# A two-layer graph kernel on eight cores: one more piece of y in float32r parts, small steps moved from POOL to DVE, six norms moved from DVE to POOL, and new orders

## The chip, the cores and the metric

The kernel runs on all 8 NeuronCores of one Trainium2 chip, one batch element on each core, with no exchange between cores. The metric is the device time in microseconds of the slowest core. TensorE is called PE in the profile, VectorE DVE, ScalarE ACT, GpSimd POOL and SyncE SP.

## What is computed

For each of 8 batch elements, with x of 1024 x 256 and a sparse non-negative adjacency of 1024 x 1024, all in float32:

```python
def _L0_gnn_ref(x, a, kernel):
    t = jnp.einsum('bnm,bmf->bnf', a, x)
    out = jax.nn.relu(jnp.einsum('bnf,fd->bnd', t, kernel))
    mask = (jnp.sum((x != 0).astype(jnp.float32), axis=-1, keepdims=True) > 0).astype(jnp.float32)
    return out * mask

def _L1_gnn_ref(x, adj, W):
    deg = jnp.sum(adj, axis=-1, keepdims=True)
    agg = jnp.einsum('bij,bjf->bif', adj, x) / jnp.maximum(deg, EPS)
    cat = jnp.concatenate([x, agg], axis=2)
    return jax.nn.relu(jnp.einsum('bnf,of->bno', cat, W))

x = _layernorm(x + _L0_gnn_ref(x, adj, L0_gnn_kernel), axis=-1)
x = _layernorm(x + _L1_gnn_ref(x, adj, L1_gnn_W), axis=-1)
```

## The kernel before

**Layer 0.** y = x K is computed first (1024 x 256), then adj y. The rows are 8 tiles of 128. x transposed arrives in 4 pieces of two row tiles (xt_in), and y goes to four PSUM banks, one for each piece. Pieces 0 and 1 are plain float32 products (project_y, L255, two records of the trace for each matmul). Pieces 2 and 3 (SPLIT = 2) are three float32r products: POOL rounds the piece (xt_round, L213), DVE takes the rest (xt_split, L844), ACT and DVE do the same for K (round_k, rest_of_k), and PE adds head x head, head x rest of K (project_y_heads, L266, L270) and rest x head (project_y_rests, L276). A tile of the adjacency is then multiplied as fp16 parts: for each tile ACT sums absolute values (abs_adj, L574, the same for w in abs_w), PE sums them over partitions together with a least value (sum_magnitudes, L302 and L303), DVE makes a power of two of it (set_scale), POOL writes the scaled high part (adj_high, L193) and DVE the low part (adj_low, L729). PE adds high x high, high x low and low x high (L337, L343, L349), eight matmuls each for a row tile. Row tile 0 is done in plain float32 (aggregate_plain, L315). y itself gets such parts too: its scale (scale_of_y) comes from sums of |x| (abs_x, sum_x) and the largest magnitude of K (top_of_k, top_across, top_of_tops, row_of_top, top_everywhere L422, square_of_top), its parts from y_high on ACT and y_low on DVE. transpose_x (L391) transposes back the first two tiles of x, since x itself lands late.

The residual (add_x), the statistics (sums, variance), the root on ACT, the reciprocal (inverse_root) and the norm on POOL (norm0, L209) give x1. POOL's norm adds a negated mean, which DVE makes (negate_mean, L760). POOL also makes the units in which x is added (units, L199) and the epsilon in them (epsilon, L204).

**Layer 1.** x1 is split in two fp16 parts (x1_high on ACT, x1_low on DVE) and transposed by a DMA on SP's queue for each tile (x1t). PE projects it by the two halves of W (project_uz_high, project_uz_low), ACT and DVE take z in parts and u (take_z, z_low, take_u), and PE adds adj z in the same three products (aggregate1, L370 to L372), the last row tile in three column parts (aggregate1_last). DVE divides by the degree, adds u (divide, L820, L830), adds x1 (residual), and norms (norm1, L768). Four stores on SP write tiles 0 to 3, 4 and 5, 6, and 7 (STORES).

**What sets the order.** Every engine runs one list, written out by hand, in order; all cross-engine order is by semaphores. PE begins with 20 matmuls on zeros (WARM_UPS). SP issues k, the four pieces, adjacency tiles 0 to 3, w, tile 4, x, tiles 5 to 7, then the transposing DMAs as x1_low finishes tiles, then the stores. Three PSUM banks turn over the row tiles of layer 0, so a tile waits for add_x and keep_degree of the tile three before it. Two banks turn over project_uz, which waits for take_u and z_low of the tile two before.

Of the kernel before, what the change touches and what calls it, by code (L numbers as in the profile page):

```python
# [4 lines left out]
P = 128  # L5


def graph_layers(nc: bass.Bass, adjt: bass.AP, x: bass.AP, xt: bass.AP, k0: bass.AP, w1: bass.AP, out: bass.AP):
# [22 lines left out]
    WARM_UPS = 20  # L31
# [12 lines left out]
    with ctx:  # L44
# [15 lines left out]
        down, least, least_y = sb("down", [P, P], bf16), sb("least", [P, 1], bf16), sb("least_y", [P, 1], bf16)  # L60
        ones_row = sb("ones_row", [1, P])
        k_in, w_in = sb("k_in", [P, FT, F]), sb("w_in", [P, FT, 2 * F])
# [15 lines left out]
        u, v, pre1, res = sb("u", [P, T, F]), sb("v", [P, T, F]), sb("pre1", [P, T, F]), sb("res", [P, T, F])  # L78
# [3 lines left out]
        std, rstd, less_mean = sb("std", [P, 2, T]), sb("rstd", [P, 2, T]), sb("less_mean", [P, T])  # L82
# [20 lines left out]

        def pair(p):
            return slice(PER * p, PER * (p + 1))
# [14 lines left out]
        xt_loaded, adj_loaded, x_loaded = sems("xt_loaded", PIECES), sems("adj_loaded", T), sem("x_loaded")  # L120
        warm_ready, ident_zero, ident_ready, consts = sem("warm_ready"), sem("ident_zero"), sem("ident_ready"), sem("consts")
# [7 lines left out]
        up_ready, eps0_ready, xup_ready, inv_w_ready = sem("up_ready"), sem("eps0_ready"), sem("xup_ready"), sem("inv_w_ready")  # L129
        y_done, yh_ready, yl_ready = sem("y_done"), sem("yh_ready"), sem("yl_ready")  # L130
        adjh_ready, adjl_ready, wh_ready, wl_ready = sem("adjh_ready"), sem("adjl_ready"), sem("wh_ready"), sem("wl_ready")
        agg0_done, pre0_first, pre0_ready, less_ready, x1_ready = sem("agg0_done"), sem("pre0_first"), sem("pre0_ready"), sem("less_ready"), sem("x1_ready")
# [5 lines left out]
        agg1_done, v_ready, pre1_ready, out_ready = sem("agg1_done"), sem("v_ready"), sem("pre1_ready"), sem("out_ready")  # L138
        stats_ready, moments_ready, std_ready, rstd_ready = (sems(n, 2) for n in ("stats_ready", "moments_ready", "std_ready", "rstd_ready"))

        STORES = [(0, T // 2), (T // 2, T - 2), (T - 2, T - 1), (T - 1, T)]
# [4 lines left out]
        def _(sp):  # L146
# [3 lines left out]
            def load_adj(i):  # L150
                sp.dma_start(adj_in[:, i], adjt[i]).then_inc(adj_loaded[i], 16)
# [6 lines left out]
            sp.dma_start(w_in[:], w1).then_inc(w_loaded, 16)  # L158
# [16 lines left out]
        def _(pool):  # L175
# [8 lines left out]
            nc.gpsimd.memset(least[:], LEAST / P).then_inc(consts, 1)  # L184
# [4 lines left out]
            nc.gpsimd.memset(col(eps0, 0), LN_EPS / X1_UP ** 2).then_inc(eps0_ready, 1)  # L189

            def adj_high(i):
                pool.wait_ge(scale_ready[i], 1)
                nc.gpsimd.tensor_scalar(adj_h[:, i], adj_in[:, i], col(scale, i), 1.0, ALU.mult, ALU.mult).then_inc(adjh_ready, 1)  # L193

            def units(i):

                pool.wait_ge(ys_ready, 1)
                pool.wait_ge(scale_ready[i], 1)
                nc.gpsimd.tensor_scalar(col(up, i), col(scale, i), y_s[:], 1.0, ALU.mult, ALU.mult).then_inc(up_ready, 1)  # L199

            def epsilon(i):

                pool.wait_ge(up_ready, i)
                nc.gpsimd.tensor_scalar(col(eps0, i), col(up, i), col(up, i), LN_EPS / X1_UP ** 2, ALU.mult, ALU.mult).then_inc(eps0_ready, 1)  # L204
# [11 lines left out]
            xt_round(1)  # L216
            adj_high(1)
            units(1)
            epsilon(1)
            adj_high(2)  # L220
            units(2)
            units(3)
            adj_high(3)
            norm0(0)
            epsilon(2)
            epsilon(3)
            norm0(1)
            adj_high(4)
            units(4)
            adj_high(5)  # L230
            norm0(2)
            adj_high(6)
            units(5)
            epsilon(4)
            norm0(3)
            epsilon(5)
            units(6)
            units(7)
            adj_high(7)
            epsilon(6)  # L240
            norm0(4)
            epsilon(7)
            norm0(5)
            norm0(6)
            adj_high(0)
            norm0(7)

        @block.tensor
        def _(pe):
# [47 lines left out]
            def sum_magnitudes(c):  # L297
# [4 lines left out]
                nc.tensor.matmul(col(sum_ps, c), down[:], col(mag, c), start=True, stop=False)  # L302
                nc.tensor.matmul(col(sum_ps, c), down[:], least[:], start=False, stop=True).then_inc(sum_done[c], 1)  # L303
# [102 lines left out]
            def project_uz_low(i):  # L406
                if i == 0:
                    pe.wait_ge(wl_ready, 1)
                for k in range(FT):
                    last = nc.tensor.matmul(uz_ps[i % 2][:], x1t[:, i, 0, k], w_l[:, k], start=False, stop=(k == FT - 1))  # L410
# [7 lines left out]
            def top_everywhere():  # L418

                pe.wait_ge(consts, 8)  # L420
# [653 lines left out]
```

## Time and profile before

| | us |
|---|---|
| median of 3 runs | 76.7 (76.4 to 79.2) |
| the profiled execution | 76.84 |
| its span, slowest core (core 3) | 74.1 |
| spans of all cores | 73.1 to 74.1 |
| busy in the span: PE, DVE, ACT, POOL | 67.1, 50.9, 34.9, 25.8 |

The span runs from the first to the last instruction of a core; 2.74 us of the profiled execution lie around it. Times in the trace are counted from the start of the span. A busy PE includes the overlap of pipelined matmuls, so the time between starts says more than the length of one.

### The profile page before, as it was taken

To read this page: it belongs to the slowest core of one execution; us is meant where nothing else is said; L and a number is where in the kernel's file an instruction comes from. 1 tells how busy PE (TensorE), PEld (TensorE's weight loads), DVE (VectorE), ACT (ScalarE), POOL (GpSimd) and SP (SyncE) were. 2 spreads that over 40 slices of the span, in tenths; PEclk is the share of its full clock that TensorE was granted. 3 is DMA by queue.
4 is the path that set the end of the run, shared out by engine and by line. 5 is a ranking of instruction groups with operands and counts; after the bars stand their busy time and mean duration, and the time that the engine had idled before them with its cause. 6 is when DMAs were issued, how large, how long until landed. Compare 5 with 4: busy or idle time off the path is not lost.

```text
span 74.1 us, 1610 instructions; the slowest of 8 cores (73.1 to 74.1 us)
## 1 busy us (share of the span) xinstructions
PE 67.1 (91%) x578; PEld 53.7 (73%) x578; DVE 50.9 (69%) x161; ACT 34.9 (47%) x83; POOL 25.8 (35%) x47
## 2 busy tenths in 40 slices
PE   4997599998999999999999999999999999999600
PEld 3784479986888888577877776657578888889500
DVE  0062047898599769999699668762031999997970
ACT  6260572995948897279803554444240023040110
POOL 5000330008999970699999209200000000000000
PEclk9999999999999999999999999999999999999996
DMA  0897999999999863000203033370000000008412
GB/s 7 268 145 207 277 283 312 343 352 303 332 285 347 310 131 73 9 9 16 55 0 71 5 69 73 67 78 5 0 0 0 0 9 0 0 0 274 150 53 93
DMA packets 7096, 9.28 MB, mean 125 GB/s; under 512 B 4656, under 2 KB 4912, under 8 KB 6960
## 3 DMA queue, kind: packets, MB, share of 16 engines
q1 hardware_dynamic: 7088, 9.18, 44.6%
q8 instruction: 4, 0.07, 0.5%
q14 instruction: 4, 0.03, 0.3%
HBM read 7.08 MB, written 1.05 MB: 110 GB/s over the span
## 4 chain that ended last, share of the span: by engine, by line
PE 74%; DMA 9%; DVE 9%; POOL 2%; issue 1%; SPq 1%; ACT 0%; DVEq 0%; POOLq 0%
PE agg_ps L337 9%; DMA xt_in<-xt 9%; PE agg_ps L349 9%; PE agg_ps L343 8%; PE uz_ps L410 5%; PE uz_ps L404 5%; PE uz_ps L403 5%; PE agg_ps L371 4%; PE agg_ps L370 4%; PE agg_ps L372 4%; PE uz_ps L255 3%; DVE y_l L723 3%; PE tr_ps L370 2%; PE sum_ps L371 2%; PE tr_ps L372 2%; PE tr_ps L371 2%
## 5 line engine op out<-in xcount | busy, mean ns | idle before, releaser
L614 ACT ACTIVATE std<-moments,eps 128x1 f32<-128x1 f32 x16 | 4.7, 293 | 20.8 <-DVE moments L756 20.8
L193 POOL TENSOR_SCALAR adj_h<-adj_in,scale 128x1024 f16<-128x1024 f32 x8 | 8.9, 1114 | 9.0 <-DVE scale L713 8.9
L729 DVE SCALAR_TENSOR_TENSOR adj_l<-adj_in,scale,adj_h 128x1024 f16<-128x1024 f32 x8 | 10.2, 1276 | 0.2 <-POOL adj_h L193 0.2
L574 ACT ACTIVATE adj_l<-adj_in 128x1024 bf16<-128x1024 f32 x8 | 8.3, 1041 | 0.0
L349 PE MATMUL agg_ps<-y_h,adj_l 128*128 128x257 f16 x56 | 8.1, 273 | 0.0
L337 PE MATMUL agg_ps<-y_h,adj_h 128*128 128x257 f16 x56 | 7.7, 273 | 0.2 <-POOL adj_h L193 0.2
L209 POOL TENSOR_SCALAR x<-pre,less_mean,rstd 128x256 f32<-128x256 f32 x8 | 6.5, 818 | 3.9 <-DVE rstd L764 2.8
L343 PE MATMUL agg_ps<-y_l,adj_h 128*128 128x256 f16 x56 | 7.7, 272 | 0.0
L782 DVE SCALAR_TENSOR_TENSOR z_l<-uz_ps,z_h 128x256 f16<-128x256 f32 x8 | 3.4, 419 | 5.5 <-ACT z_h L623 5.4
L371 PE MATMUL agg_ps<-z_l,adj_h 128*128 128x256 f16 x24 | 6.5, 273 | 0.0
L372 PE MATMUL agg_ps<-z_h,adj_l 128*128 128x256 f16 x24 | 6.5, 273 | 0.0
L370 PE MATMUL agg_ps<-z_h,adj_h 128*128 128x256 f16 x24 | 6.5, 272 | 0.0
L337 PEld LDWEIGHTS agg_ps<-y_h,adj_h 128*128 128x128 f16 x56 | 5.2, 97 | 1.7 <-POOL adj_h L193 0.6
L751 DVE BATCH_NORM_STATS2 stats<-pre 128x6 f32<-128x256 f32 x15 | 6.2, 419 | 0.1
L404 PE MATMUL uz_ps<-w_h,x1t 128*128 128x512 f16 x16 | 6.1, 379 | 0.0
L403 PE MATMUL uz_ps<-w_h,x1t 128*128 128x512 f16 x16 | 6.1, 379 | 0.0
L343 PEld LDWEIGHTS agg_ps<-y_l,adj_h 128*128 128x128 f16 x56 | 5.3, 97 | 0.9
L349 PEld LDWEIGHTS agg_ps<-y_h,adj_l 128*128 128x128 f16 x56 | 5.3, 98 | 0.7
L623 ACT ACTIVATE z_h<-uz_ps 128x256 f16<-128x256 f32 x8 | 3.0, 381 | 5.7 <-PE uz_ps L410 5.7
L255 PE MATMUL uz_ps<-k_in,xt_in 128*128 128x256 f32 x16 | 4.3, 392 | 1.3 <-DMA xt_in<-xt 1.3
L429 PE MATMUL agg_ps<-warm 128*128 128x256 f16 x20 | 4.0, 391 | 1.1 <-DVE warm L884 1.1
L410 PE MATMUL uz_ps<-w_l,x1t 128*128 128x512 f16 x16 | 4.8, 379 | 0.0
(130 smaller groups left out, 168.2 us busy)
## 6 DMA issues: line engine op xcount, KB each, us to landing
adj_in<-adjt SPq DMA_DIRECT2D x8, 512.0 KB, 12.4
xt_in<-xt SPq DMA_DIRECT2D x4, 256.0 KB, 6.5
x_in<-x SPq DMA_DIRECT2D x1, 1024.0 KB, 15.5
w_in<-w SPq DMA_DIRECT2D x1, 512.0 KB, 11.6
out<-res SPq DMA_DIRECT2D x1, 512.0 KB, 3.4
k_in<-k SPq DMA_DIRECT2D x1, 256.0 KB, 2.8
out<-res SPq DMA_DIRECT2D x1, 256.0 KB, 2.7
out<-res SPq DMA_DIRECT2D x2, 128.0 KB, 1.9
```

Of the source, the lines that this page charges most:

```text
L193: nc.gpsimd.tensor_scalar(adj_h[:, i], adj_in[:, i], col(scale, i), 1.0, ALU.mult, ALU.mult).then_inc(adjh_ready, 1)
L337: nc.tensor.matmul(agg_ps[i % 3][:, 0:F + 1], adj_block(adj_h, i, k), y_h[:, k, 0:F + 1], start=(k == 0), stop=False)
L343: nc.tensor.matmul(agg_ps[i % 3][:, 0:F], adj_block(adj_h, i, k), y_l[:, k], start=False, stop=False)
L349: last = nc.tensor.matmul(agg_ps[i % 3][:, 0:F + 1], adj_block(adj_l, i, k), y_h[:, k, 0:F + 1], start=False, stop=(k == T - 1))
L370: nc.tensor.matmul(bank[:, 0:F], adj_block(adj_h, i, k), z_h[:, k], start=(k == 0), stop=False)
L371: nc.tensor.matmul(bank[:, 0:F], adj_block(adj_h, i, k), z_l[:, k], start=False, stop=False)
L372: last = nc.tensor.matmul(bank[:, 0:F], adj_block(adj_l, i, k), z_h[:, k], start=False, stop=(k == T - 1))
L403: nc.tensor.matmul(uz_ps[i % 2][:], x1t[:, i, 0, k], w_h[:, k], start=(k == 0), stop=False)
L404: nc.tensor.matmul(uz_ps[i % 2][:], x1t[:, i, 1, k], w_h[:, k], start=False, stop=False)
L410: last = nc.tensor.matmul(uz_ps[i % 2][:], x1t[:, i, 0, k], w_l[:, k], start=False, stop=(k == FT - 1))
L574: nc.scalar.activation(adj_l[:, i].bitcast(bf16), adj_in[:, i], ACT.Abs, accum_out=col(mag, i)).then_inc(mag_ready[i], 1)
L729: nc.vector.scalar_tensor_tensor(adj_l[:, i], adj_in[:, i], col(scale, i), adj_h[:, i], ALU.mult, ALU.subtract).then_inc(adjl_ready, 1)
```

## The change

- SPLIT is 1: pieces 1, 2 and 3 of y are float32r products. Piece 0 stays plain float32.
- 17 warm-ups instead of 20.
- adj_in, adj_l, w_in and w_l have 16 more columns. One of them holds the least value, so the absolute sum on ACT takes it in, and sum_magnitudes is one matmul instead of two.
- units and epsilon are on DVE instead of POOL; negate_mean is gone, since POOL's norm0 subtracts the mean.
- norm1 of tiles 0 to 5 is on POOL, with a semaphore of its own (first_out) for the first two stores.
- v uses pre0's memory.
- The orders of PE, ACT, DVE and POOL are new. SP's is the same.

The diff, cut to what the text speaks of:

```diff
-    WARM_UPS = 20
+    PAD = 16
+    WARM_UPS = 17
...
-        SPLIT = 2
+        SPLIT = 1
...
-                sp.wait_ge(out_ready, end)
+                sp.wait_ge(first_out if end <= POOL_NORMS else out_ready, end if end <= POOL_NORMS else end - POOL_NORMS)
...
             def norm0(i):
                 pool.wait_ge(rstd_ready[0], i + 1)
-                pool.wait_ge(less_ready, i + 1)
-                nc.gpsimd.tensor_scalar(x1[:, i], pre0[:, i], col(less_mean, i), rstd[:, 0, i:i + 1], ALU.add, ALU.mult).then_inc(x1_ready, 1)
+                nc.gpsimd.tensor_scalar(x1[:, i], pre0[:, i], moments[:, 0, i, 0:1], rstd[:, 0, i:i + 1], ALU.subtract, ALU.mult).then_inc(x1_ready, 1)
+
+            def norm1(i):
+                pool.wait_ge(rstd_ready[1], i + 1)
+                nc.gpsimd.tensor_scalar(res[:, i], pre1[:, i], moments[:, 1, i, 0:1], rstd[:, 1, i:i + 1], ALU.subtract, ALU.mult).then_inc(first_out, 1)
...
-                nc.tensor.matmul(col(sum_ps, c), down[:], col(mag, c), start=True, stop=False)
-                nc.tensor.matmul(col(sum_ps, c), down[:], least[:], start=False, stop=True).then_inc(sum_done[c], 1)
+                nc.tensor.matmul(col(sum_ps, c), down[:], col(mag, c), start=True, stop=True).then_inc(sum_done[c], 1)
...
+            transpose_x(0)
+            top_across()
             project_y(0, 0)
-            top_across()
+            top_everywhere()
+            transpose_x(1)
             project_y(0, 1)
-            project_y(1, 0)
-            transpose_x(0)
-            top_everywhere()
-            project_y(1, 1)
+            project_y_heads(1, 0)
+            project_y_heads(2, 0)
+            project_y_rests(1, 0)
+            project_y_heads(1, 1)
             sum_x(0)
             sum_x(1)
...
+            project_y_rests(1, 1)
+            project_y_rests(2, 0)
             project_y_heads(2, 1)
+            aggregate_plain(0, 2)
             project_y_rests(2, 1)
...
+            sum_magnitudes(1)
             sum_rows(7)
-            aggregate_plain(4, 6)
-            high_y_high(1, 0, 4)
+            aggregate_plain(2, 6)
+            high_y_high(1, 0, 2)
+            aggregate_plain(6, 8)
+            high_y_high(1, 2, 4)
             sum_magnitudes(2)
-            aggregate_plain(6, 8)
             high_y_high(1, 4, 8)
             sum_magnitudes(3)
             high_y_low(1, 0, 8)
-            low_y_high(1, 0, 2)
-            high_y_high(2, 0, 4)
-            low_y_high(1, 2, 8)
-            high_y_high(2, 4, 8)
+            low_y_high(1, 0, 6)
+            sum_magnitudes(T)
+            high_y_high(2, 0, 8)
+            sum_magnitudes(4)
             high_y_low(2, 0, 4)
...
             y_high(0)
             y_high(1)
+            abs_adj(1)
             y_high(2)
-            abs_adj(1)
             y_high(3)
             abs_adj(2)
             x_scaled(1)
             abs_adj(3)
...
             xt_split(0)
+            square_of_top()
+            xt_split(1)
+            scale_of_y()
+            xt_split(2)
...
+            keep_degree(2)
+            w_low()
...
             variance(1, 4)
+            residual(6)
             inverse_root(1, 3)
+            variance(1, 5)
+            sums(1, 6)
+            divide_part(0)
+            inverse_root(1, 4)
+            residual_part(0)
+            variance(1, 6)
+            divide_part(1)
+            sums_part(0)
+            residual_part(1)
+            divide_part(2)
+            sums_part(1)
+            residual_part(2)
             inverse_root(1, 5)
...
             sums_part(2)
             inverse_root(1, 6)
             variance(1, 7)
```

POOL's new list is: xt_round 0, 1, 2; adj_high 1, 2, 3; norm0(0); adj_high(4); norm0(1); adj_high 5, 6, 7; norm0 2, 3, 4; adj_high(0); norm0 5, 6, 7; norm1 0 to 5.

## Rows read from the trace of the kernel before

**Rows 1.** The cores: span and mean granted TensorE clock.
```profile
core 3: 74.1 us, clock 0.991
```

**Rows 2.** Waits of TensorE: who waited for whom, total us, times, longest.
```profile
PE uz_ps L255 <- DMA xt_in<-xt: 1.3, 1, 1.3
...
PE agg_ps L337 <- POOL adj_h L193: 0.2, 1, 0.2
```

**Rows 3.** Windows: length, busy us of PE, PEld, DVE, ACT, POOL; clock, DMA.
```profile
18.00:24.00 6.00, 6.00 (x54) 5.19 (x55) 5.19 (x16) 4.57 (x11) 5.84 (x8) 1.00 0.97 319
...
60.00:66.00 6.00, 6.00 (x58) 5.37 (x56) 5.93 (x23) 1.76 (x6) 0.00 (x0) 1.00 0.00 0
```

**Rows 4.** Timeline, core 3: start, length, engine, line, op, xcount, [idle before <-releaser].
```profile
8.21 1.13 PE L255 MATMUL uz_ps<-k_in,xt_in 128*128 128x256 f32 x4 [1.30 <-DMA xt_in<-xt]
...
8.70 0.62 POOL L213 TENSOR_SCALAR xt_r<-xt_in 128x512 fp32r<-128x512 f32 x1 [6.69 <-DMA xt_in<-xt]
...
9.18 0.38 PE L391 MATMUL agg_ps<-ident,xt_in 128*128 128x128 f32 x2
...
9.49 0.48 PE L422 MATMUL agg_ps<-k_row,ones_row 1*128 1x128 f32 x2
...
9.90 1.13 PE L255 MATMUL uz_ps<-k_in,xt_in 128*128 128x256 f32 x4
...
12.90 0.40 PE L266 MATMUL tr_ps<-k_r,xt_r 128*128 128x256 f32 x2
...
13.62 0.40 PE L266 MATMUL tr_ps<-k_r,xt_r 128*128 128x256 f32 x2
...
16.23 0.17 PE L302 MATMUL sum_ps<-mag,down 128*128 128x1 bf16 x1
...
16.26 0.16 PE L303 MATMUL sum_ps<-least,down 128*128 128x1 bf16 x1
...
16.63 1.11 PE L315 MATMUL agg_ps<-y,adj_in 128*128 128x257 f32 x4
...
17.95 0.62 PE L337 MATMUL agg_ps<-y_h,adj_h 128*128 128x257 f16 x4 [0.20 <-POOL adj_h L193]
...
18.55 1.05 ACT L574 ACTIVATE adj_l<-adj_in 128x1024 bf16<-128x1024 f32 x1
```

**Rows 5.** Timeline of core 4 around the two roundings.
```profile
8.42 1.93 POOL L213 TENSOR_SCALAR xt_r<-xt_in 128x512 fp32r<-128x512 f32 x2 [6.41 <-DMA xt_in<-xt]
...
9.20 0.68 DVE L844 TENSOR_TENSOR xt_rest<-xt_in,xt_r 128x512 fp32r<-128x512 f32 x1
```

**Rows 6.** Timeline of core 1, TensorE alone.
```profile
1.06 4.45 PE L429 MATMUL agg_ps<-warm 128*128 128x256 f16 x20 [1.06 <-DVE warm L884]
5.30 1.60 PE L255 MATMUL uz_ps<-k_in,xt_in 128*128 128x256 f32 x4
...
6.85 1.89 PE L255 MATMUL uz_ps<-k_in,xt_in 128*128 128x256 f32 x8
```

**Rows 7.** Groups by line and form: xcount, busy us, mean ns, idle before, releasers.
```profile
L209 POOL TENSOR_SCALAR x<-pre,less_mean,rstd 128x256 f32<-128x256 f32 x8 | 6.5, 818 | 3.9 <-DVE rstd L764 2.8 <-DVE less_mean L760 1.0
...
L760 DVE TENSOR_SCALAR less_mean<-moments 128x1 f32<-128x1 f32 x8 | 1.2, 146 | 0.0
```

**Rows 8.** Timeline of the tail, core 3.
```profile
66.16 6.01 SPq L171 DMA_DIRECT2D out<-res  x4
...
69.75 0.28 DVE L830 SCALAR_TENSOR_TENSOR v<-agg_ps,rdeg,u 128x64 f32<-128x64 f32 x1
...
71.40 0.41 DVE L768 TENSOR_SCALAR res<-pre,moments,rstd 128x256 f32<-128x256 f32 x1
```

**Rows 9.** DMA issues: count, size of each, median us from issue to landing.
```profile
out<-res SPq DMA_DIRECT2D x1, 256.0 KB, 2.7
out<-res SPq DMA_DIRECT2D x2, 128.0 KB, 1.9
x1t<-x_parts SPq DMA_TRANSPOSE x8, 2.5
```

More of the change, by code:

```diff
@@ L409, in project_uz_low @@
                 for k in range(FT):
-                    last = nc.tensor.matmul(uz_ps[i % 2][:], x1t[:, i, 0, k], w_l[:, k], start=False, stop=(k == FT - 1))
+                    last = nc.tensor.matmul(uz_ps[i % 2][:], x1t[:, i, 0, k], w_low_all[:, k], start=False, stop=(k == FT - 1))
                 last.then_inc(uz_done, 1)
@@ L451, in _ @@
             sum_rows(0)
-            aggregate_plain(0, 4)
-            sum_magnitudes(1)
             sum_rows(1)
@@ L551, in _ @@
[L551 to L553 removed]
+            aggregate1(2, 5, 7)
             aggregate1(5, 1, 2)
[L555 removed]
+            aggregate1(0, 7, 8)
+            aggregate1(1, 6, 8)
             aggregate1(5, 2, 3)
+            aggregate1(3, 6, 7)
+            aggregate1(2, 7, 8)
+            aggregate1(4, 4, 5)
+            aggregate1(5, 3, 4)
+            aggregate1(3, 7, 8)
+            aggregate1(4, 5, 7)
+            aggregate1(5, 4, 6)
@@ L896, in _ @@
             keep_y(3)
+            set_scale(1)
+            units(1)
+            mask_rows()
+            keep_first_row()
             y_low(1)
+            adj_low(1)
             y_low(2)
-            set_scale(1)
-            keep_first_row()
-            mask_rows()
+            set_scale(2)
+            epsilon(1)
             y_low(3)
-            adj_low(1)
-            set_scale(2)
             set_scale(3)
             add_x_first()
+            sums(0, 0)
+            units(2)
+            variance(0, 0)
@@ L907, in _ @@
+            keep_degree(0)
+            set_scale(OF_W)
+            units(3)
             adj_low(2)
-            sums(0, 0)
-            keep_degree(0)
-            variance(0, 0)
+            inverse_root(0, 0)
+            set_scale(4)
+            keep_degree(1)
             add_x(1)
-            negate_mean(0)
-            inverse_root(0, 0)
             sums(0, 1)
-            set_scale(OF_W)
             variance(0, 1)
-            keep_degree(1)
+            units(4)
+            inverse_root(0, 1)
@@ L918, in _ @@
+            epsilon(2)
             adj_low(3)
-            negate_mean(1)
-            inverse_root(0, 1)
             x1_low(0)
-            set_scale(4)
+            adj_low(4)
+            add_x(2)
+            set_scale(5)
             keep_degree(2)
-            x1_low(1)
-            adj_low(4)
-            w_low()
-            set_scale(5)
-            add_x(2)
-            sums(0, 2)
-            variance(0, 2)
-            add_x(3)
-            keep_degree(3)
-            negate_mean(2)
+            w_low()
@@ L934, in _ @@
+            sums(0, 2)
+            set_scale(6)
+            variance(0, 2)
+            units(5)
+            epsilon(3)
+            add_x(3)
+            x1_low(1)
+            set_scale(7)
+            keep_degree(3)
+            sums(0, 3)
+            epsilon(4)
+            degrees(0)
+            invert_w()
+            add_x(4)
+            keep_degree(4)
+            units(6)
+            units(7)
+            z_low(0)
+            sums(0, 4)
             inverse_root(0, 2)
-            set_scale(6)
@@ L951, in _ @@
+            adj_low(7)
             z_low(1)
-            negate_mean(4)
+            x1_low(3)
             inverse_root(0, 4)
+            epsilon(5)
             add_x(5)
-            keep_degree(5)
+            keep_degree(6)
             sums(0, 5)
-            x1_low(3)
-            adj_low(7)
-            variance(0, 5)
-            set_scale(0)
             add_x(6)
             sums(0, 6)
+            variance(0, 5)
+            epsilon(6)
+            x1_low(4)
+            z_low(2)
             inverse_root(0, 5)
-            x1_low(4)
@@ L965, in _ @@
-            degrees(1)
-            negate_mean(5)
-            z_low(2)
-            variance(0, 6)
-            keep_degree(6)
-            x1_low(5)
-            negate_mean(6)
-            add_x(7)
-            inverse_root(0, 6)
-            sums(0, 7)
+            variance(0, 6)
+            x1_low(5)
+            inverse_root(0, 6)
+            add_x(7)
+            sums(0, 7)
+            z_low(3)
+            degrees(1)
+            adj_low(0)
+            variance(0, 7)
             degrees(2)
-            variance(0, 7)
@@ L977, in _ @@
             keep_degree(7)
-            negate_mean(7)
+            x1_low(6)
+            z_low(4)
+            epsilon(7)
             inverse_root(0, 7)
-            x1_low(6)
             degrees(3)
-            z_low(3)
             x1_low(7)
-            adj_low(0)
-            z_low(4)
             degrees(4)
             z_low(5)
-            degrees(5)
             z_low(6)
             z_low(7)
+            degrees(5)
             divide(0)
```

325 lines of the change are left out of this document (142 added, 183 removed).

## Prediction

> **What bounds the kernel now.** I began with the view of the cores: all eight end within about a microsecond, and core 3 is the slowest [rows 1], so one core's trace stands for the time. Then the waits of TensorE: after the warm-up only two are listed, 1.3 us for the second piece of x transposed and 0.2 us for the first scaled block of the adjacency [rows 2]. The windows say the same for the body: from 18 us on TensorE is busy 6.00 of 6.00 us in the first and in the last full stretch before the tail [rows 3]; no start-to-start step there shows a hole. So the time has three parts: a start of about 18 us with waits in it, a dense body of TensorE work, and a tail on VectorE, ScalarE and the store. A faster other engine gains nothing in the body; it gains only if a wait of the start goes, if TensorE work goes, or if the tail shortens. The profiled execution took 76.84 us with a span of 74.1 us, so 2.74 us lie around the span. It stands 0.14 us above the median of 76.7. The sum is made on 76.84 and 0.14 is taken off at its end.
>
> **The start, term by term (core 3).**
> 1. *Piece 1 through the rounding.* Now TensorE begins piece 1 at 8.21, when it has landed [rows 4]. Changed, it waits for POOL's rounding, 0.62 us [rows 4], and a handover (piece 2: POOL starts 0.08 us after landing, so I take 0.08). It begins at 8.9: **+0.7**.
> 2. *Work put ahead of that wait.* Both transposes of x and top_everywhere move ahead of piece 1. Two transposes' records begin 0.11 apart, so two pairs are 0.44; top_everywhere holds TensorE from 9.49 to the next product at 9.90, 0.41 [rows 4]. Together **-0.85**, since TensorE idles there anyway for the 1.3 us of [rows 2]. If a core has no such idle time this is worth 0.
> 3. *Piece 1 in three fp32r products.* One row tile in fp32 is four records, 8.21 to 9.18, 0.97 us. A tile in three fp32r products is the step from 12.90 to 13.62, 0.72 us [rows 4]. Two tiles: **-0.5**.
> 4. *The first scaled block.* TensorE stands from about 17.5 (four records of 0.22 from 16.63) to 17.95 [rows 4]. Scale 1 comes earlier. y's scale needs piece 1's heads from 8.9, piece 2's rounding (9.5) and the rest of piece 1 (10.0), four half tiles of 0.24 each and the sums: PE is through at 11.0, DVE at 11.4. ACT then has two y_high pieces, the second behind a copy on DVE, and the first magnitude (1.24) until about 14.6; DVE's last copy of y holds scale 1 until about 15.5. So POOL starts block 1 near 15.6, and TensorE reaches its first product only at 16.8, behind six of the eight steps of aggregate_plain. The stall goes: **-0.4**. What is late next is ScalarE (term 6).
> 5. *A third rounding and a third split.* POOL rounds three pieces back to back, and DVE splits each. On core 4 a rounding that met a split took long: two roundings cover 1.93 us where one alone is 0.62 [rows 5]. On core 3 the pair met and neither was stretched. If they exclude each other, split 0 waits for round 1 and the rests of piece 1 wait about 0.2 on TensorE, with more later; if not, nothing. I take **+0.2**, bounds 0 and 0.5.
>
> The Trainium skill (SBUF - State Buffer, "SBUF: two separate sides") says that a VectorE instruction with two SBUF inputs and a GpSimd instruction that reads SBUF exclude each other for their whole length. By that rule the term is nearer 0.5 than 0.2, as every split would find a rounding in front of it.
>
> 6. *ScalarE's magnitudes, asked for sooner.* Now block 3's magnitude starts at 18.55 and takes 1.05 plus 0.19, and TensorE sums it at once; w's comes next but one on ScalarE [rows 4]. Changed, TensorE asks for both about 1 us sooner (for w more, as sum T stands before the second block's products), and sum 4 comes right after the second block's first product. ScalarE itself gets ahead by only 0.5 to 0.7, as its y_high pieces start at y's scale, one microsecond earlier, but two wait for copies on DVE. Behind a late sum TensorE waits in order. I take 0.2 for sum 3 and 0.25 for sum 4: **+0.45**, bounds 0 (ScalarE has caught up) and 1.2 (one more magnitude, 1.05 [rows 4]).
>
> Sum of the start: 0.7 - 0.85 - 0.5 - 0.4 + 0.2 + 0.45 = **-0.4**.
>
> **The body.** Nine magnitude sums lose their second matmul; 16.23 to 16.26 is 0.03 us [rows 4], nine are **-0.25**. The reorderings neither add nor remove a product. units and epsilon leave POOL for DVE, where a one-column step is 0.15 [rows 7]; seven and seven come, eight negated means go: 6 x 0.15 = 0.9 us more for DVE over the body, in whose first stretch it was busy 5.19 of 6 us [rows 3]. They lie beside TensorE's dense work: 0. If that cover is gone, DVE is late with x1_low, the transposing DMA (2.5 us from issue to landing, [rows 9]) follows it on SP's queue, and project_uz stands. By my steps the second one would be ready at 33.2 and is asked for at 33.9; with w_low pushed behind a block of POOL it is 34.5, a stall of 0.65. Lower price 0, upper 0.65. Taking the mean's negation away costs nothing on POOL, which waits for the reciprocal anyway. The padded column makes an activation one element longer: 0.
>
> **The tail.** After the last matmul DVE runs from 69.75 to 71.81 [rows 8]. One part's residual leaves that chain and one reciprocal enters it: 0. Six norms leave DVE, but they lay before the last block, and DVE waits for TensorE at 69.75 anyway: 0. They go to POOL at 0.55 (its mean with blocked ones is 0.82 [rows 7]). norm 3 now waits for a reciprocal behind block 6's residual, so the 512 KB store is issued near 68.7 instead of 66.16 [rows 8], and norm 5 for one behind the last residual (70.35), so the 256 KB store goes out near 71.0, on SP right ahead of the last two. All of 1 MB then drains in the last 5 us. A store of 256 KB lands 2.7 us after its issue and one of 128 KB 1.9 [rows 9]: twice the bytes add 0.8, so a store of 256 KB right before the last ones delays them by up to 0.8, and by nothing if its data are through first. I take **+0.35**, bounds 0.1 and 0.8.
>
> Total: -0.4 - 0.25 + 0.35 = -0.3, and 76.84 - 0.3 - 0.14 = 76.4. On a core such as 1, where eight records run through from 6.85 without a wait for piece 1 [rows 6], term 1 is free and term 2 worth nothing, but three warm-ups go too: 20 of them cover 1.06 to 5.30 there, 0.21 each [rows 6]; of the 0.63 us real work at half rate gets back the half, 0.3. Such a core gains 0.3 + 0.5 + 0.4 = 1.2 where core 3 gains 0.85 + 0.5 + 0.4 - 0.7 = 1.05, a little more. I forecast **76.2 us**.
>
> **Rivals.**
> *A, the order holds everywhere.* No wait of terms 5 and 6, stores hidden to 0.1: 0.7 - 0.85 - 0.5 - 0.4 - 0.25 + 0.1 = -1.2; 75.5, and 75.1 where the slow start of the clock favours it. For: sums and magnitudes have their own slack after the first four. Against: sum 3 is taken now the moment it is ready [rows 4].
> *B, given back.* The body stalls 0.65 at project_uz and the stores cost 0.8: 76.84 - 0.14 - 0.65 + 0.65 + 0.8 = 77.5; with the stall alone 77.05, with the stores alone 76.85. For: both bounds come from rows. Against: TensorE has later blocks to fill with.
> *C, slower: the clock of one core rises late.* Warm-ups end near 4.6; then transpose_x and top_across wait for a load and for k's maximum, so TensorE may idle up to 1 us before its clock is up. On core 1 the granted clock was still 1.2 GHz when real work began: four records took 1.60 us, against 1.13 at 2.4 GHz [rows 6, 4]. Should it stay at 1.2 GHz through y's products, the 3 to 4 us of them double: +1.5 net of the idle time at 8.9, and +2 against the forecast, 78.2. It decides if half-rate products are seen after 8.9 on any core, as the slowest core is the time. Against: on every core the warm-ups before were dense and it rose by 6.4.
>
> The Trainium skill (TensorE: Matmul & The Clock Gate, "What's actually happening") says that the point at which the clock rises is set by a free-running window and varies by run. By that, three warm-ups fewer would leave the time of the rise alone, and C would need the idle time itself.
>
> *D, the fp32r split does not pay:* piece 1 would have to cost more than 0.97 a tile; the rows of pieces 2 and 3 speak against it, so it has no chance of its own.
>
> **How the numbers follow.** Forecast (75.7 to 76.7) 0.45; A 0.28; B 0.15; C 0.12. The range that leaves 2 in 10 out is 75.1 to 77.5: it cuts A's best end, B with both mishaps and most of C. A difference of 2% (1.5 us) is about what a measurement of this kernel can tell from none. Faster by over 2% (below 75.2): half of A and 0.04 of the forecast's low end, 0.18. Slower (above 78.2): most of C, 0.08. Within: 0.74.
>
> **What would show it.** Term 1: first product of piece 1 at landing + 0.7. Term 2: no transpose after it. Term 3: 0.72 a tile in piece 1. Term 4: POOL's first block near 15.6 and no wait of L337. Term 6: waits of the sums' matmuls for magnitudes of ACT. Body: 6.00 of 6.00 in the windows. Tail: stores issued near 68 and 70.5, and the last landing more than 1.9 after its issue. The forecast is wrong if project_uz waits for x1t, if the sums wait over 1 us, or if one core's clock rises late.

## The result and the profile of the changed kernel

The changed kernel takes 81.65 us (median of 4 runs, 81.03 to 82.79), the kernel before beside it 76.55. The ratio is 1.068, 95% interval 1.054 to 1.082: slower, by about 5 us, where I forecast 76.2 with 75.1 to 77.5. The chip has an occasional slower state: every ratio, and every time from here on, is of the runs outside it, and the traces of runs 6, 7, 9, 10 and 11 were taken in it.

The profiled execution took 81.68 us, with a span of 79.9 on core 0. Four of the page's groups, in its section 5 (busy us and mean ns of one, then idle time before and its releaser):

```profile
L206 POOL TENSOR_SCALAR x<-pre,moments,rstd 128x256 f32<-128x256 f32 x8 | 13.1, 1638 | 10.7 <-DVE rstd L771 10.7
L202 POOL TENSOR_SCALAR adj_h<-adj_in,scale 128x1024 f16<-128x1024 f32 x8 | 9.9, 1249 | 9.4 <-DVE scale L713 9.4
L210 POOL TENSOR_SCALAR res<-pre,moments,rstd 128x256 f32<-128x256 f32 x6 | 7.8, 1315 | 13.5 <-DVE rstd L771 13.5
...
L619 ACT ACTIVATE x_parts<-x 128x256 f16<-128x256 f32 x8 | 3.3, 414 | 7.8 <-POOL x L206 7.8
```

The first row answers to [rows 7]: the same eight norms, 818 ns then, 1638 now. The second layer's six take 1315 ns where I had priced 0.55 us. And ScalarE waits 7.8 us for the x1 that the norms write.

Waits of TensorE, core 0 (who waited for whom, total, times, longest), against two rows in [rows 2]:

```profile
PE agg_ps L308 <- DMA adj_in<-adjt: 0.6, 1, 0.6
PE uz_ps L396 <- DMA x1t<-x_parts: 0.5, 2, 0.3
PE sum_ps L363 <- DVE adj_l L729: 0.5, 1, 0.5
PE tr_ps L260 <- POOL xt_r L214: 0.5, 1, 0.5
PE uz_ps L396 <- issue: 0.3, 1, 0.3
PE agg_ps L330 <- POOL adj_h L202: 0.3, 1, 0.3
PE sum_ps L296 <- DVE scale L713: 0.2, 1, 0.2
```

Windows, core 0 (length, busy us of PE, PEld, DVE, ACT, POOL, clock, DMA share, GB/s), the first and third as in [rows 3]:

```profile
18.00:24.00 6.00, 5.83 (x53) 4.73 (x52) 5.89 (x19) 5.00 (x10) 3.13 (x3) 1.00 0.96 324
48.00:54.00 6.00, 5.23 (x32) 2.78 (x31) 2.98 (x12) 2.88 (x9) 1.22 (x1) 1.00 0.12 23
60.00:66.00 6.00, 6.00 (x57) 5.39 (x56) 4.14 (x14) 0.54 (x3) 0.25 (x1) 1.00 0.01 3
72.00:76.00 4.00, 0.00 (x0) 0.00 (x0) 2.10 (x10) 0.29 (x1) 2.88 (x3) 1.00 0.40 155
```

The body has holes now: TensorE is busy 5.23 of 6 us from 48 on. In the last window it is through, and POOL works 2.88 of 4 us. The chain that ended last runs through both kinds of norm (L206 and L210 have 7% of the span each) and the steps behind them:

```profile
DVE 34%; PE 19%; POOL 15%; DMA 12%; issue 6%; ACT 3%; SPq 3%; POOLq 2%; DVEq 0%
```

The issues of the stores, with their landing times, against [rows 9]:

```profile
out<-res SPq DMA_DIRECT2D x1, 512.0 KB, 3.1
...
out<-res SPq DMA_DIRECT2D x1, 256.0 KB, 3.7
out<-res SPq DMA_DIRECT2D x2, 128.0 KB, 3.8
```

Over the eight cores (medians, one profiled execution), in us:

| | before | changed |
|---|---|---|
| first product of project_uz(0) | 29.2 | 29.3 |
| TensorE ends | 69.0 | 71.1 |
| VectorE ends, behind that | 2.2 | 2.6 |
| last store lands, behind its issue | 1.95 | 3.6 |
| last store lands, behind TensorE's end | 4.2 | 7.6 |

TensorE's end carries 2.1 us of the loss and the tail 3.4, together 5.5, where the median span grew by 5.3 (73.6 to 78.95).

### The profile page after: what moved, and what is told of

Same layout as the page of the kernel before. It is cut to its first block, busy times and chain, and to the rows that moved or that the text cites. A ratio compares the mean times of both kernels' runs of the same rounds, so it can differ in the third digit from the quotient of the medians.

```text
span 79.9 us, 1590 instructions; the slowest of 8 cores (78.5 to 79.9 us)
## 1 busy us (share of the span) xinstructions
PE 67.8 (85%) x570; PEld 52.6 (66%) x570; DVE 51.1 (64%) x162; ACT 35.2 (44%) x83; POOL 34.5 (43%) x41
## 4 chain that ended last, share of the span: by engine, by line
DVE 34%; PE 19%; POOL 15%; DMA 12%; issue 6%; ACT 3%; SPq 3%; POOLq 2%; DVEq 0%
DMA adj_in<-adjt 12%; DVE adj_l L729 9%; POOL x L206 7%; POOL res L210 7%; DVE pre L742 3%; DVE pre L827 3%; DVE stats L751 3%; DVE x_parts L785 3%; SPq L155 2%; PE uz_ps L396 2%; DVE y L719 2%; DVE pre L832 2%; DVE y_l L723 2%; PE uz_ps L403 2%; PE uz_ps L397 2%
## 5 line engine op out<-in xcount | busy, mean ns | idle before, releaser
L206 POOL TENSOR_SCALAR x<-pre,moments,rstd 128x256 f32<-128x256 f32 x8 | 13.1, 1638 | 10.7 <-DVE rstd L771 10.7
L202 POOL TENSOR_SCALAR adj_h<-adj_in,scale 128x1024 f16<-128x1024 f32 x8 | 9.9, 1249 | 9.4 <-DVE scale L713 9.4
L210 POOL TENSOR_SCALAR res<-pre,moments,rstd 128x256 f32<-128x256 f32 x6 | 7.8, 1315 | 13.5 <-DVE rstd L771 13.5
L729 DVE SCALAR_TENSOR_TENSOR adj_l<-adj_in,scale,adj_h 128x1024 f16<-128x1024 f32 x8 | 10.7, 1344 | 0.1
L571 ACT ACTIVATE adj_l<-adj_in 128x1025 bf16<-128x1025 f32 x8 | 8.4, 1049 | 0.6 <-DMA adj_in<-adjt 0.6
L330 PE MATMUL agg_ps<-y_h,adj_h 128*128 128x257 f16 x56 | 7.8, 273 | 0.3 <-POOL adj_h L202 0.3
L785 DVE TENSOR_TENSOR x_parts<-x,x_parts 128x256 f16<-128x256 f32 x8 | 4.6, 570 | 4.8 <-ACT x_parts L619 4.8
L396 PE MATMUL uz_ps<-w_h,x1t 128*128 128x512 f16 x16 | 6.1, 381 | 0.8 <-DMA x1t<-x_parts 0.5
L619 ACT ACTIVATE x_parts<-x 128x256 f16<-128x256 f32 x8 | 3.3, 414 | 7.8 <-POOL x L206 7.8
L363 PE MATMUL agg_ps<-z_h,adj_h 128*128 128x256 f16 x24 | 6.5, 272 | 0.0
L330 PEld LDWEIGHTS agg_ps<-y_h,adj_h 128*128 128x128 f16 x56 | 5.1, 97 | 1.7 <-POOL adj_h L202 0.8
```

The lines of the kernel that those rows point to most:

```text
L202: nc.gpsimd.tensor_scalar(adj_h[:, i], adj_in[:, i, 0:N], col(scale, i), 1.0, ALU.mult, ALU.mult).then_inc(adjh_ready, 1)
L206: nc.gpsimd.tensor_scalar(x1[:, i], pre0[:, i], moments[:, 0, i, 0:1], rstd[:, 0, i:i + 1], ALU.subtract, ALU.mult).then_inc(x1_ready, 1)
L210: nc.gpsimd.tensor_scalar(res[:, i], pre1[:, i], moments[:, 1, i, 0:1], rstd[:, 1, i:i + 1], ALU.subtract, ALU.mult).then_inc(first_out, 1)
L330: nc.tensor.matmul(agg_ps[i % 3][:, 0:F + 1], adj_block(adj_h, i, k), y_h[:, k, 0:F + 1], start=(k == 0), stop=False)
L396: nc.tensor.matmul(uz_ps[i % 2][:], x1t[:, i, 0, k], w_h[:, k], start=(k == 0), stop=False)
L571: nc.scalar.activation(adj_l[:, i, 0:N + 1].bitcast(bf16), adj_in[:, i, 0:N + 1], ACT.Abs, accum_out=col(mag, i)).then_inc(mag_ready[i], 1)
```

## The experiments

**Theory S:** the subtract on POOL is itself slow: `negate_mean` had let the norm be (pre + less_mean) x rstd, and the change makes it (pre - mean) x rstd. **The operand rival (O in the expectations):** its operand costs, since the mean now comes from `moments`, a strided view. **The rival of the placement (M):** the reordered lists or the stores cost, whatever the arithmetic.

**1. One word, in 14 norms.** The mean is added instead of subtracted, so the output is another.

```diff
-                nc.gpsimd.tensor_scalar(x1[:, i], pre0[:, i], moments[:, 0, i, 0:1], rstd[:, 0, i:i + 1], ALU.subtract, ALU.mult)
+                nc.gpsimd.tensor_scalar(x1[:, i], pre0[:, i], moments[:, 0, i, 0:1], rstd[:, 0, i:i + 1], ALU.add, ALU.mult)
```
(the same word in norm1 on POOL)

> The changed kernel with one word different in POOL's norm0 and norm1: ALU.add in place of ALU.subtract, on the same operands (so means are added and the values differ; the instructions are the same in number and size). Theory S (the subtract itself is slow on POOL): a norm of 128x256 falls from 1.22 us to 0.55, the six norms at the end from 7.8 us busy to 3.5, and the time from 81.6 to 76 to 77. Rival O (the operand read from moments, with a step of two elements, is slow): the norm stays at 1.22 and the time at 81.6. Rival M (the new orders or the stores cost the time): the norm falls to 0.55 but the time stays above 79.

76.93 us (76.63 to 77.51, 5 runs), 1.010 of before (1.005 to 1.015). Groups of POOL, as above:

```profile
L206 POOL TENSOR_SCALAR x<-pre,moments,rstd 128x256 f32<-128x256 f32 x8 | 7.9, 984 | 13.3 <-DVE rstd L771 13.3
L210 POOL TENSOR_SCALAR res<-pre,moments,rstd 128x256 f32<-128x256 f32 x6 | 3.6, 601 | 16.6 <-DVE rstd L771 16.6
```

The operands are as in the changed kernel, and the norms fall from 1638 to 984 and from 1315 to 601 ns. Norms with nothing of VectorE beside them take 1.22 us with the subtract and 0.55 with the add. By the ratios, 1.068 and 1.010, one word is 5.8 of the 6.8%, 4.4 of the 5.2 us. The operand rival falls; the placement and the stores can own only the remaining 1%.

**2. The subtract alone, in the kernel before:** norm0 takes the mean from `moments` with ALU.subtract, and the eight calls of `negate_mean` go.

```diff
-                pool.wait_ge(less_ready, i + 1)
-                nc.gpsimd.tensor_scalar(x1[:, i], pre0[:, i], col(less_mean, i), rstd[:, 0, i:i + 1], ALU.add, ALU.mult)
+                nc.gpsimd.tensor_scalar(x1[:, i], pre0[:, i], moments[:, 0, i, 0:1], rstd[:, 0, i:i + 1], ALU.subtract, ALU.mult)
```

> The kernel before with only its norm0 on POOL changed: it subtracts the mean from moments, and the eight negate_mean of DVE are gone. Theory S: norm0 takes 1.22 us alone instead of 0.55, x1 of each tile is 0.7 to 1.2 us later, TensorE stalls for x1t once or more in layer 1, time 77 to 79 (0.5 to 2 above before). Rival M (the subtract is cheap in a good order): 76.5, no difference. Eight DVE steps fewer give back at most 0.1.

77.39 us (4 runs), 1.013 (1.004 to 1.023):

```profile
L208 POOL TENSOR_SCALAR x<-pre,moments,rstd 128x256 f32<-128x256 f32 x8 | 10.8, 1354 | 2.1 <-DVE rstd L763 2.1
```

818 [rows 7] becomes 1354 ns, and TensorE's median end goes from 68.7 (the middle one of the three executions profiled with before's body: the kernel before, run 3, run 8) to 69.8. So norms that stand beside dense TensorE work reach its end with some 1.1 of the 4.3 us that the eight grew by. TensorE's holes say the same. From 17.7 us on, the steps from one matmul's start to the next that are longer than 0.33 us add up, beyond the usual 0.11 of each, to 1.0 to 1.1 us on every core. In run 3, which has before's body, there is none.

**3. The form itself.** Before, with ten more steps on POOL after norm0(7), whose results nobody reads:

```diff
+            for a0, b0, op0, op1, wide in FORMS:
...
+                nc.gpsimd.tensor_scalar(dst, src, s0, s1, op0, op1).then_inc(scratch_done, 1)
```

> The kernel before with ten more steps on POOL after its last norm, where POOL is idle, each waited for, writing to memory that is not used any more: ten forms of tensor_scalar with two operations. Theory S (the subtract costs, whatever its operands): on 256 columns add-mult 0.55 and subtract-mult 1.22; mult-subtract 1.22 and mult-add 0.55; subtract with one or two constants 1.22 as well; on 512 columns subtract about 2.4 and add about 0.95, so that the price is by the column. Rival P (only a subtract by a pointer as first operation is slow): mult-subtract and the constants stay at 0.55. The time of the whole is as before, 76.5, as nothing waits for POOL there.

The time stays as it was (75.89 in its one run, beside 76.02). The first of the ten, add-multiply, takes 0.55. Windows of POOL alone around the other nine, core 3 (length, busy, clock, DMA share, GB/s):

```profile
46.25:48.75 2.50, 2.41 (x1) 1.00 0.51 105
48.75:50.10 1.35, 1.23 (x1) 1.00 0.00 0
50.10:50.75 0.65, 0.55 (x1) 1.00 0.00 0
50.75:52.00 1.25, 1.15 (x1) 1.00 0.00 0
52.00:52.60 0.60, 0.47 (x1) 1.00 0.00 0
52.60:54.80 2.20, 2.07 (x1) 1.00 0.00 0
54.80:55.60 0.80, 0.76 (x1) 1.00 0.00 0
55.60:56.75 1.15, 1.07 (x1) 1.00 0.00 0
56.75:57.30 0.55, 0.40 (x1) 1.00 0.00 0
```

In this order: subtract-multiply beside VectorE's adj_low (2.41), multiply-subtract (1.23) and multiply-add (0.55), subtract (1.15) and add (0.47) with a constant factor, subtract-multiply and add-multiply at 512 columns (2.07 and 0.76), both with constants alone (1.07 and 0.40). The other cores show the same to 0.01 us. The subtract costs twice the add or more in either position and with any operand, and most of it goes by the column: (2.07 - 1.23)/256 = 3.3 ns a column, against (0.76 - 0.55)/256 = 0.8. (All four have two per-row operands. Alone, the subtract-multiply of 128x256 took 1.22 us in the changed kernel, as the multiply-subtract here.) So rival P of the expectation, that only a subtract by a pointer in first place is slow, falls too.

**4. The same word in the first layer alone**, which parts the loss by place. The output is another here too.

```diff
             def norm0(i):
...
-                nc.gpsimd.tensor_scalar(x1[:, i], pre0[:, i], moments[:, 0, i, 0:1], rstd[:, 0, i:i + 1], ALU.subtract, ALU.mult).then_inc(x1_ready, 1)
+                nc.gpsimd.tensor_scalar(x1[:, i], pre0[:, i], moments[:, 0, i, 0:1], rstd[:, 0, i:i + 1], ALU.add, ALU.mult).then_inc(x1_ready, 1)
```

> The changed kernel with ALU.subtract replaced by ALU.add in the first layer's eight norms alone (same operands; the mean is added, so x1 and what follows from it are other numbers); the six second norms on POOL keep the subtract. It parts the 4 us that both together gave back (81.65 to 77.73). If the loss lies in the body, where x1 comes late to the projections and holds POOL up ahead of the next rounding: TensorE ends at 68.2 to 68.7 as with add in both, and only POOL's last norms are late, its five norms at the end taking 6.5 us where they took 3: the time is 78.3 to 79.2. If the second norms on POOL are the larger part: TensorE ends no later than 68.7 but POOL ends over 2 us behind VectorE and the time is 79.7 or more.

78.92 and 79.31 us, 1.040 (1.034 to 1.046). TensorE's median end, 68.7, and the time are those of the first case (68.2 to 68.7, 78.3 to 79.2), the time at its upper edge; POOL ends 0.5 us behind VectorE. What neither case had is the stores. POOL's rows of norm1, core 0, first with add in the first layer alone, then with add in both:

```profile
62.67 1.39 POOL L210 TENSOR_SCALAR res<-pre,moments,rstd 128x256 f32<-128x256 f32 x1 [12.60 <-DVE rstd L771]
65.35 6.45 POOL L210 TENSOR_SCALAR res<-pre,moments,rstd 128x256 f32<-128x256 f32 x5 [1.29 <-DVE rstd L771]
```

```profile
62.26 0.72 POOL L210 TENSOR_SCALAR res<-pre,moments,rstd 128x256 f32<-128x256 f32 x1 [12.60 <-DVE rstd L771]
64.94 1.19 POOL L210 TENSOR_SCALAR res<-pre,moments,rstd 128x256 f32<-128x256 f32 x2 [1.97 <-DVE rstd L771]
66.76 0.56 POOL L210 TENSOR_SCALAR res<-pre,moments,rstd 128x256 f32<-128x256 f32 x1 [0.63 <-DVE rstd L771]
67.50 0.59 POOL L210 TENSOR_SCALAR res<-pre,moments,rstd 128x256 f32<-128x256 f32 x1 [0.19 <-DVE rstd L771]
69.31 0.56 POOL L210 TENSOR_SCALAR res<-pre,moments,rstd 128x256 f32<-128x256 f32 x1 [1.22 <-DVE rstd L771]
```

With the subtract POOL runs five norms without a pause; with the add it waits for reciprocals. The last store lands 7.3 us behind TensorE's end, against 5.4 with add in both. So the two layers lose in different places. The first layer's subtract moves TensorE's end by 2.4 us (71.1 to 68.7; by the ratios, 1.068 and 1.040, 2.1 us of the time). The second layer's moves the tail by 1.9 (1.040 to 1.010: 2.3 us). The ratio in the middle stands on two runs.

**5. The change without its mistake:** a negated mean for both layers on VectorE, added on POOL; the whole computation.

```diff
+                pool.wait_ge(less_ready[0], i + 1)
+                nc.gpsimd.tensor_scalar(x1[:, i], pre0[:, i], less_mean[:, 0, i:i + 1], rstd[:, 0, i:i + 1], ALU.add, ALU.mult).then_inc(x1_ready, 1)
```
(norm1 alike; 14 calls of `negate_mean`, each after its `variance`)

> The changed kernel with the mean negated on DVE again for layer 0 and for the six norms of layer 1 on POOL, which add it. The result is the full computation. Theory S: norms at 0.55, time 76 to 77, near the forecast of 76.2 for the change as I had priced it. If 14 more steps of 0.15 on DVE bind, 0.5 more than the run with add on the same operands. Rival M: above 79.

77.76 us (77.57 to 77.78, 3 runs), 1.017 (1.009 to 1.025): above the 76 to 77 expected. Some 3.9 of the 5.2 us come back with the whole computation done. Whether the 14 negations cost something stays open: this kernel is 0.8 us slower than run 1's, as the second case of the expectation had it, but the intervals of the two ratios overlap, and the traces show no cost (TensorE ends at 68.4 against 68.5, the last store lands 5.4 us behind it in both). It is still slower than before. VectorE ends 2.2 behind TensorE as before, but the last store lands 3.1 us after issue instead of 1.95.

**6. The second norms back on VectorE** with before's order of its tail; norm0 keeps the subtract.

```diff
-                nc.gpsimd.tensor_scalar(res[:, i], pre1[:, i], moments[:, 1, i, 0:1], rstd[:, 1, i:i + 1], ALU.subtract, ALU.mult).then_inc(first_out, 1)
...
+            inverse_root(1, 1)
...
+            norm1(0)
+            norm1(1)
+            inverse_root(1, 2)
+            divide(4)
...
```

> The changed kernel with norm1 of all tiles back on DVE and DVE's list of layer 1 from the first divide on as before; norm0 still subtracts on POOL. Theory S splits the loss in two: the tail (last matmul to the end of the last norm: 2.2 us before, about 3.1 changed, plus 1.9 us more landing of the stores that start together) and TensorE's late end (71.8 against 69.6). This run takes away the first part only: 78 to 79. Rival T (all of it is the tail): 76.5. Rival F (all of it is the front and body): 81.

78.89 us (3 runs), 1.032 (1.024 to 1.040). TensorE ends at 70.5, late as with any subtract in norm0; the last store lands 2.0 us after issue again, but VectorE ends 3.8 us behind TensorE. Before's tail list does not fit behind the new body; moving norms off POOL trades the crowded stores for a longer VectorE.

**7. Six stores** instead of four, on kernel 5.

```diff
-        STORES = [(0, T // 2), (T // 2, T - 2), (T - 2, T - 1), (T - 1, T)]
+        STORES = [(0, 2), (2, 4), (4, 5), (5, 6), (6, 7), (7, 8)]
```

> The version with the negated means, and the output stored in six pieces (tiles 0-1, 2-3, 4, 5, 6, 7) instead of four. Theory D (the last stores are late because the bytes of tiles 4 and 5 and of 0 to 3 leave just before them: last landing 2.6 to 3.4 us after its issue, against 1.9 before): the first 256 KB leave near 64, tile 4 near 68, and the last landing comes 2.0 to 2.5 after its issue; 0.3 to 0.7 us faster than the version with four stores (77.8), so 77.1 to 77.5. Rival Q (the number of stores is what costs): 0.3 slower.

76.49 us (76.21 to 76.52, 5 runs), 1.005 (1.0005 to 1.010), against 1.017 (1.009 to 1.025) unsplit: more than the 0.3 to 0.7 us expected. DMA issues, core 0 (count, size, median us to landing):

```profile
out<-res SPq DMA_DIRECT2D x2, 256.0 KB, 2.7
out<-res SPq DMA_DIRECT2D x4, 128.0 KB, 2.2
```

On core 0 the first bytes leave 1.7 us earlier (65.94, not 67.65), and over the eight cores the last store lands 2.35 us after issue, not 3.1. The split is the only edit, and the time falls by 1.2%, so the crowding of the stores is a cause of the tail's loss. Run 9 below agrees: four stores of the old sizes but further apart land as before's.

**8. Six stores on the kernel before**, the control.

> The kernel before with its result stored in six pieces (tiles 0-1, 2-3, 4, 5, 6, 7) instead of four, nothing else. In its own trace the last two stores land 1.9 to 2.0 us after issue, so no large store stands in their way: no change, 76.0 to 76.7. If the pieces cost on SP's queue, where each is issued after a wait, the last one lands later and the time is 0.2 to 0.6 longer. A gain of over 0.3 would say that the stores already held up each other there.

75.94 beside 76.09 us: 0.9985 (0.995 to 1.002), no change. In before the two large stores do meet (on core 0 issued at 65.47 and 67.16, landed at 69.62 and 70.25), but both have landed when the third is issued at 70.44. Nothing large stood in front of the last two, and they land as before, 1.9 us after issue.

**9 and 10. Orders of VectorE's tail and of TensorE.** On kernel 5: each reciprocal of layer 1 right behind its statistics; then, in addition, half of high_y_low(1) ahead of the sum of block 3's magnitudes and high_y_high(7) ahead of project_uz_high(1).

```diff
             sums(1, 1)
+            variance(1, 0)
+            variance(1, 1)
             negate_mean(1, 0)
+            negate_mean(1, 1)
+            divide(2)
+            residual(2)
             inverse_root(1, 0)
+            inverse_root(1, 1)
             sums(1, 2)
...
```

```diff
+            high_y_low(1, 0, 4)
             sum_magnitudes(3)
-            high_y_low(1, 0, 8)
+            high_y_low(1, 4, 8)
...
+            high_y_high(7, 0, 8)
             project_uz_high(1)
```

> The version with the negated means and with DVE's list of layer 1 in another order: each tile's variance, negated mean and reciprocal come right after its statistics, so POOL can norm tiles 0 to 5 before the last block is divided; four stores. Theory D: the 512 KB store leaves near 64.5 and the 256 KB store near 66, the last landing is 1.9 to 2.0 us after its issue, and the time falls by 0.7 to 1.3 to 76.5 to 77.0, at or under before if TensorE's end stays at its earlier 68.3 to 68.6 (before: 69.0). Rival: DVE waits for roots of ACT in its list and divides late; the end of DVE moves from 2.2 us after the last matmul to 2.6 or more and the gain is eaten.

> As tail_order, and two products moved on TensorE: the sum for tile 3 comes after half of the first block's second product, and the second project_uz after the first product of row tile 7. In the runs with the fast norm TensorE stands 0.35 us at that sum and 0.5 + 0.18 us around that project_uz. If these waits end the stall for good, TensorE's last matmul comes 0.6 to 1.0 us sooner (67.5 to 67.8) and the time is 75.6 to 76.3, below before. Rival: the waits only move to the next step (adj_low of tile 5, z_low), gain under 0.3.

One run each: 77.7 and 76.79 us. The reciprocals right behind the statistics put POOL and the first stores ahead (core 0: 66.80 and 68.99 instead of 67.65 and 69.99), and the last store lands 2.0 us after issue. But VectorE ends 3.87 us behind TensorE instead of 2.2, which is the expectation's rival: the time is where it was. Whether 76.79 is a gain of the second edit, one run can't say.

**11. The two moves of TensorE on the six stores**, to see that edit by itself.

> The changed kernel with a negated mean added in both layers, the result stored in six pieces, and two moves on TensorE: half of high_y_low(1) ahead of the sum of block 3's magnitudes, and high_y_high(7) ahead of project_uz_high(1), so that the waits of 0.34 and 0.50 us of the two have work in front of them. If those waits are hidden by it, TensorE ends 0.5 us earlier than with six stores alone (68.5 to 69.7 on its cores) and the time is 75.9 to 76.4 beside its 76.5 to 77.4, level with the kernel before or 0.3 under it. If they move on to what follows, as with the other order of VectorE's tail, TensorE ends 0 to 0.2 us earlier and the time is 76.5 to 77.2.

76.5 us (4 runs), 1.006 (1.001 to 1.011), beside 1.005 with six stores alone. On core 0 two holes are left where there had been two: 0.35 us in the block 1 products with y_l, which is not ready when they come sooner, and 0.41 at a later project_uz_high. Filling in work ahead of a late operand moved the waits: TensorE ends 0.1 us earlier on core 0, and the time shows no gain. None of the versions beats the kernel before.

## Why the prediction was wrong

**The step that failed** is the sentence "Taking the mean's negation away costs nothing on POOL, which waits for the reciprocal anyway". I priced an instruction that went and not the one whose operation changed with it: from add to subtract. No row of before shows a subtract on POOL, so this was an operation without a price, and it had to be bounded from both sides; I let its cost be that of the add. Run 3 shows 1.23 against 0.55 us, runs 1 and 2 that it carries. The cover was misjudged too: POOL had idle time of 3.9 us in the group of the norms [rows 7], and eight norms take 8 x (1638 - 818) ns = 6.6 us more. What was late next was ScalarE's x1_high, x1's transposing DMA and project_uz (L396), and block 4's high part, which stood behind a norm in POOL's order (L330). The longest hole is at the first product that needs row tile 0's low part (L363). VectorE makes that part behind a z_low, which waits for ScalarE's z_high, which stands behind an x1_high that waits for a norm (core 0):

```profile
46.35 1.22 POOL L206 TENSOR_SCALAR x<-pre,moments,rstd 128x256 f32<-128x256 f32 x1 [1.08 <-DVE rstd L771]
47.61 0.42 ACT L619 ACTIVATE x_parts<-x 128x256 f16<-128x256 f32 x1 [1.89 <-POOL x L206]
...
48.29 0.38 ACT L623 ACTIVATE z_h<-uz_ps 128x256 f16<-128x256 f32 x1
48.70 0.43 DVE L789 SCALAR_TENSOR_TENSOR z_l<-uz_ps,z_h 128x256 f16<-128x256 f32 x1 [1.60 <-ACT z_h L623]
...
49.10 1.28 DVE L729 SCALAR_TENSOR_TENSOR adj_l<-adj_in,scale,adj_h 128x1024 f16<-128x1024 f32 x1
...
50.44 0.28 PE L363 MATMUL sum_ps<-z_h,adj_h 128*128 128x256 f16 x1 [0.50 <-DVE adj_l L729]
```

TensorE's holes, counted as in run 2, are 2.8 us on the median core in the changed kernel and 0.84 with the add: the subtract's share is 2.0 us of the 2.6 by which their median ends differ (71.1 and 68.5). Most of the rest lies ahead of the first norm, where the two executions differ too: POOL's first block starts at 15.5 and 15.0.

**The same failure in the tail:** "They go to POOL at 0.55". They took 1.315 on the mean. On core 0 five of them run back to back from 68.43 to 74.88, so the store of tiles 0 to 3 goes out at 72.4 us, 0.65 behind TensorE's end, where the forecast had 68.7, ahead of it. All four stores go within 3.4 us.

**The start.** Terms 1 and 4 held. On core 0 piece 1's first product begins at 8.13, behind a rounding that starts at 7.45:

```profile
7.45 0.62 POOL L214 TENSOR_SCALAR xt_r<-xt_in 128x512 fp32r<-128x512 f32 x1 [5.42 <-DMA xt_in<-xt]
8.11 0.69 DVE L851 TENSOR_TENSOR xt_rest<-xt_in,xt_r 128x512 fp32r<-128x512 f32 x1 [1.39 <-POOL xt_r L214]
...
8.28 0.99 POOL L214 TENSOR_SCALAR xt_r<-xt_in 128x512 fp32r<-128x512 f32 x1 [0.21 <-DMA xt_in<-xt]
...
9.33 0.50 PE L260 MATMUL tr_ps<-k_r,xt_r 128*128 128x256 f32 x2 [0.46 <-POOL xt_r L214]
```

That is 0.68 behind the start of the rounding (term 1: +0.7). No wait for block 1's high part came up (the one at L330 is for block 4). Term 5: the second rounding, beside split 0, took 0.99 instead of 0.62, and TensorE waited 0.46 for it, near the upper bound that I had kept and not taken; four of the eight cores show this wait. The Trainium skill (SBUF - State Buffer, "SBUF: two separate sides") has VectorE instructions with two SBUF inputs and GpSimd's shut each other out. The trace largely agrees: the two overlap from 8.28 to 8.80, and 0.37 of these 0.52 us were added to the rounding; in run 3 a subtract beside adj_low took 2.41 us. Term 6 came for sum 3 alone on six of the eight cores: the step into L296 is 0.34 us longer than the usual, against 0.2 + 0.25. On cores 3 and 5 the sums wait 1.1 and 0.8 us. POOL's first block starts at 14.4 to 15.2 on the cores of run 1 (median 15.0), where I forecast 15.6. Net: with the subtract gone, project_uz(0) begins at 28.3 (median) against 28.65 to 29.2 in three executions of before: 0.65 from their median of 28.95, where start and second matmuls were to give 0.4 + 0.25. That they agree is in part luck: terms 5 and 6 missed by +0.26 and -0.11, and the three executions of before differ by 0.5 among themselves.

**The body gave it back.** Rival B's stall at project_uz(1) came, most of it. With the add the step into it is 0.61 us on core 0 where 0.11 is usual, so 0.50 of the 0.65 that I had worked out as a bound. The row:

```profile
32.95 0.39 PE L396 MATMUL uz_ps<-w_h,x1t 128*128 128x512 f16 x1 [0.34 <-DMA x1t<-x_parts]
```

The sign of being wrong that the prediction named, project_uz waiting for x1t, is there on all eight cores, 0.3 us of idle time on seven of them and 1.0 on core 5. On the median core TensorE ends at 68.5, 0.2 before the 68.7 of before.

**The tail's term** was +0.35 with bounds 0.1 and 0.8, by store sizes. With the add the last store lands 5.4 us behind TensorE against 4.2: +1.2, over the bound even without the slow norms. VectorE's later end is 0.2 of it (2.4 behind TensorE against 2.2), the longer landing the rest (2.9 us after issue against 1.95). I had let only the 256 KB store delay the last two; in fact 1 MB leaves each of eight cores within 3.5 us. Even cleaned of the subtract, then, the change comes to -0.2 + 1.2 = +1.0 us by the traces and 0.8 us (1.0%) by the times. That is rival B with both of its mishaps, 77.5, to which I had given 0.15: 1.010 of 76.7 is 77.5. That the number agrees so closely is luck as well, as the stall was smaller than its bound and the stores' term larger.

**Rival C** did not come. On all eight cores the matmuls of project_y start 0.22 us apart, the step of 2.4 GHz, from 6.2 us on at the latest (6.5 before; at 1.2 GHz it was 0.43 there), and no half-rate product follows. The mean granted clock over the span is 0.96 to 0.98. By the Trainium skill (TensorE: Matmul & The Clock Gate, "What's actually happening") three warm-ups fewer would leave the time of its rise alone. The 6.2 and 6.5 us, of one execution each, do not speak against that.

**Open:** the front alone in the kernel before, and 20 warm-ups in the changed one, were not tried. Why the stores land later when they stand closer, by their own core's bytes or by those of the seven others, no run parts. Run 7 gave back 0.7 us of the landing and 1.2% of the time.

## What to carry to other kernels

Price an edit that removes a preparation by the instruction that it changes downstream: a mean negated on VectorE at 0.15 us bought an add instead of a subtract on POOL, worth 0.68 us each. An operation that the trace never shows on that engine has no price, so keep a bound for it well above its neighbour's price, or measure it in idle time at the end of a queue, as run 3 does without moving the time. And where the last norms move to another engine, list the times at which all stores leave, not only the last one's size.

## What was unexpected of the hardware

- POOL's subtract with 128x256 f32 took 1.07 to 1.23 us where add took 0.40 to 0.55, 3.3 against 0.8 ns a column. VectorE's norm with the same subtract takes 0.41 us [rows 8].
- A POOL norm with add took 0.98 us on the mean in the changed order and 0.82 in before's. In run 1 (core 7) six of the eight took 0.55; the two that took 1.88 and 2.69 ran beside VectorE's adj_low.
- A store of 128 KB issued last landed 1.95 us after issue when the stores stood 0.7 to 3.3 us apart, 2.3 to 2.6 with six smaller ones and 2.9 to 3.6 with four of them packed into 3.5 us, on all eight cores at once (medians of the cores).
